# Moving semaphore clears, casts, a normalisation and two small loads in an eight-block transformer kernel

**Profiler page.** One profiled execution on the slowest core, in us unless ns is written; L12 is line 12 of the kernel. 1 busy time (PEld: TensorE's weight loads), 2 busy tenths in 40 slices (PEclk: granted clock), 3 DMA queues, 4 the chain that ended last, 5 costly groups with the idle time before them and its releaser, 6 DMA issues. The chain is left out here.

```text
span 1730.6 us, 23911 instructions
## 1 busy us (share of the span) xinstructions
PE 1359.7 (79%) x6594; PEld 1010.3 (58%) x6614; DVE 1427.6 (82%) x3181; ACT 936.4 (54%) x1951; POOL 559.0 (32%) x585
## 2 busy tenths in 40 slices
PE   3888448885999677366764881689999899988888
PEld 2444214444788543244623881578888788867776
DVE  5999778984887687699488899988999899878786
ACT  3477656662333163666425441368888788733433
POOL 0000014443110022200005123215777577766551
PEclk9899779997999867588886996899999999999999
DMA  5230020000000040355200100336888698888874
GB/s 216 91 125 13 0 79 1 0 0 1 1 1 0 3 146 1 97 195 170 80 1 0 50 25 18 110 101 200 246 247 248 220 266 257 248 240 248 243 232 156
DMA packets 92289, 197.96 MB, mean 114 GB/s; under 512 B 16040, under 2 KB 25384, under 8 KB 91312
## 3 DMA queue, kind: packets, MB, share of 16 engines
q1 hardware_dynamic: 65088, 105.82, 18.3%
q0 software_dynamic: 27120, 91.25, 18.2%
HBM read 181.30 MB, written 15.73 MB: 114 GB/s over the span
## 5 line engine op out<-in xcount | busy, mean ns | idle before, releaser
L2492 POOL DMA_INDIRECT L3f_gd<-rows,idx x160 | 191.6, 1198 | 192.0 <-DVE L3f_gd L2721 163.8
L2492 POOL DMA_INDIRECT L3f_gu<-in_L_ffn_e_up,idx x160 | 168.7, 1054 | 71.3 <-issue 47.2
L2560 PE MATMUL L3f_o_ps<-L3f_euh,L3f_ath 128*128 128x512 f32 x352 | 146.4, 416 | 22.9 <-DVE L3f_atl L2702 20.4
L2548 PE MATMUL L3f_h_ps<-L3f_xh,L3f_edh 128*128 128x512 f32 (+1 forms) x384 | 143.9, 375 | 6.7 <-DVE L3f_xl L2707 6.7
L1030 POOL TENSOR_TENSOR wgu<-L0f_hid,magic 128x1408 bf16<-128x1408 f32 x16 | 45.2, 2825 | 316.5 <-DVE L0f_hid L1101 316.5
L2548 PE MATMUL L3f_h_ps<-L3f_xh,L3f_edl 128*128 128x512 f32 (+1 forms) x384 | 143.4, 373 | 0.0
L2548 PE MATMUL L3f_h_ps<-L3f_xl,L3f_edh 128*128 128x512 f32 (+1 forms) x384 | 143.2, 373 | 0.0
L2532 PE MATMUL L3f_g_ps<-L3f_oh 128*128 128x128 f32 x704 | 100.3, 289 | 53.7 <-DVE L3f_oh L2689 47.9
L2560 PE MATMUL L3f_o_ps<-L3f_euh,L3f_atl 128*128 128x512 f32 x352 | 138.8, 394 | 0.0
L2560 PE MATMUL L3f_o_ps<-L3f_eul,L3f_ath 128*128 128x512 f32 x352 | 138.6, 394 | 0.0
L2532 PEld LDWEIGHTS L3f_g_ps<-L3f_oh 128*128 128x128 f32 x704 | 94.2, 200 | 64.2 <-issue 55.1
(11 more groups left out here) (583 smaller groups left out, 3733.3 us busy)
## 6 DMA issues: line engine op xcount, KB each, us to landing
L3f_eu<-in_L_ffn_e_up SPq DMA_DIRECT2D x96, 256.0 KB
L3f_ed<-in_L_ffn_e_down SPq DMA_DIRECT2D x96, 256.0 KB
L2x_ed<-in_L_ffn_e_down SPq DMA_DIRECT2D x32, 256.0 KB, 3.3
rows<-L2x_eo SPq DMA_DIRECT2D x32, 256.0 KB, 2.3
wgu<-in_L_ffn_w_gate_upT SPq DMA_DIRECT2D x4, 1408.0 KB, 8.2
X<-in_x SPq DMA_DIRECT2D x4, 1024.0 KB, 10.3
L0x_V<-in_ctxT SPq DMA_DIRECT2D x8, 512.0 KB, 4.1
L1f_C<-in_ctx SPq DMA_DIRECT2D x2, 2048.0 KB, 13.0
```

Source lines behind the costliest of these rows:

```text
L2492: pool.indirect_dma_start(buf[j % ND][:, :], None, table, bass.IndirectOffsetOnAxis(ap=idx[:, j:j + 1], axis=0)).then_inc(sem[j % ND], 16)
L2548: last = pe.matmul(h_ps[h][:, 0:cols], lhsT=w[h][:, c, :], rhs=x[:, c, 0:cols], start=(c == 0 and m == 0), stop=(c == DC - 1 and m == 2))
L2560: last = pe.matmul(o_ps[a][:, :], lhsT=w[h][:, a * P:(a + 1) * P], rhs=x[h][:, :], start=False, stop=False)
```

**Starting point.**

- median of 3 runs: 1729.82 us (1727.39 to 1730.53)
- profiled execution, its own time: 1732.33 us
- its span: 1730.6 us
- busy: TensorE matmul / weight load: 1359.7 / 1010.3 us
- busy: VectorE: 1427.6 us
- busy: ScalarE: 936.4 us
- busy: GpSimd: 559.0 us

**Computes.**

```python
x = x + tanh(g_xattn[0]) * wkv(w0, u0, layernorm(x), ctx)          # L0_xattn: decaying sums over time
x = x + tanh(g_ffn[0])   * bitnet(layernorm(x), W_gate_up, W_down) # L0_ffn: weights rounded to -1, 0, 1
x = x + tanh(g_xattn[1]) * linear_attention(layernorm(x), ctx, ...)
x = x + tanh(g_ffn[1])   * spline(layernorm(x), ...)
x = x + tanh(g_xattn[2]) * wkv(time_decay, time_first, layernorm(x), ctx)
x = x + tanh(g_ffn[2])   * top2_experts(layernorm(x), ...)
x = x + tanh(g_xattn[3]) * decay_attention(layernorm(x), ctx, ...) # ends in a layer norm of its own
x = x + tanh(g_ffn[3])   * retrieval(layernorm(x), Wq, keys, e_down, e_up)
```

**Patch.**

1. Ternary: TensorE's matmul stands ahead of the 58 clears.
2. L2x: `w` and `u` become `tw` and `tu`, tensors that span two stages; SP loads them at the end of its queue in L1f and waits for them there. The waits for them in L2x are gone. L1f has one semaphore more.
3. L3x: for the last three tiles instead of the last one, VectorE takes the statistics itself (`AT = NT - 3`), ScalarE's squares and GpSimd's means for them are gone, and the second half of `sims` is copied by VectorE.
4. L3r: the 24 clears stand behind TensorE's last pair. The casts of `at` to `I` are done by ScalarE (`places`, one instruction a tile, for the pair before), with the semaphore `places_kept` on which GpSimd and VectorE wait; ScalarE's loop is written out. The best 8 sums go straight to `FW`, which is clamped once at the end. `stat` keeps the negated mean times the root instead of the mean.
5. L3f: `xs` is made by ScalarE, between its two first `edh`. One clear more.

```diff
@@ -138,7 +138,7 @@
-def wkv_phase(nc, R, A, name, gate, w_name, u_name, KV=None, rows_dram=None, raw=None):
+def wkv_phase(nc, R, A, name, gate, w_name, u_name, KV=None, rows_dram=None, raw=None, wu=None):
@@ -158,7 +158,8 @@
     root = w2 if first else ph.sb("root", [P, NT])
-    w, u, a, eu, kb, lam, ntg = (ph.sb(n, [P, DC]) for n in ("w", "u", "a", "eu", "kb", "lam", "ntg"))
+    w, u = wu or (ph.sb("w", [P, DC]), ph.sb("u", [P, DC]))
+    a, eu, kb, lam, ntg = (ph.sb(n, [P, DC]) for n in ("a", "eu", "kb", "lam", "ntg"))
     V = [ph.sb(f"V{k}", [P, DC, T]) for k in range(3)]
@@ -238,11 +239,11 @@
             load_w(0)
-        sp.dma_start(w[:, :], A[w_name].rearrange("(c p) -> p c", p=P),
-                     allow_slow_non_contiguous=True).then_inc(wu_in, 16)
-        sp.dma_start(u[:, :], A[u_name].rearrange("(c p) -> p c", p=P),
-                     allow_slow_non_contiguous=True).then_inc(wu_in, 16)
         if first:
+            sp.dma_start(w[:, :], A[w_name].rearrange("(c p) -> p c", p=P),
+                         allow_slow_non_contiguous=True).then_inc(wu_in, 16)
+            sp.dma_start(u[:, :], A[u_name].rearrange("(c p) -> p c", p=P),
+                         allow_slow_non_contiguous=True).then_inc(wu_in, 16)
             load_w(1)
@@ -515,7 +516,6 @@
         else:
-            act.wait_ge(wu_in, 32)
             act.activation(w[:, :], w[:, :], ACT.Exp).then_inc(w_min, 1)
@@ -735,7 +735,6 @@
         else:
-            dve.wait_ge(wu_in, 32)
             dve.tensor_scalar(kb[:, :], u[:, :], SHIFT + 19.0, 83.0, ALU.max, ALU.min).then_inc(made, 1)
@@ -795,8 +794,8 @@
     def _(pe):
+        pe.matmul(s_ps[:, :], lhsT=R["ones"][:, :], rhs=sums[:, :], start=True, stop=True).then_inc(added, 1)
         ph.tidy(pe)
-        pe.matmul(s_ps[:, :], lhsT=R["ones"][:, :], rhs=sums[:, :], start=True, stop=True).then_inc(added, 1)
@@ -1405,7 +1404,7 @@
-def spline_phase(nc, R, A, gate, mean):
+def spline_phase(nc, R, A, gate, mean, tw, tu):
@@ -1459,6 +1458,7 @@
         ph.sem(n) for n in ("kept", "wsel", "summed", "copied", "turned", "turned_back", "mixed", "mixed_back", "proj"))
+    wu_in = ph.sem("wu_in")
     block = ph.start()
@@ -1478,6 +1478,10 @@
             sp.dma_start(w[:, :, :], A[n].rearrange("(c p) n -> p c n", p=P)).then_inc(w_in, 16)
+
+        for x, n in ((tw, "L2_xattn_time_decay"), (tu, "L2_xattn_time_first")):
+            sp.dma_start(x[:, :], A[n].rearrange("(c p) -> p c", p=P), allow_slow_non_contiguous=True).then_inc(wu_in, 16)
+        sp.wait_ge(wu_in, 32)
@@ -1973,7 +1977,7 @@
     X, stats = R["X"], R["stats"]
-    HT, EARLY, HD = NT // 2, 4, 4
+    HT, EARLY, HD, AT = NT // 2, 4, 4, NT - 3
     ident = R["ident"]
@@ -2001,7 +2005,7 @@
         pool.wait_ge(part_made, 1)
-        for t in range(NT - 1):
+        for t in range(AT):
             pool.wait_ge(x_ready, t + 1)
@@ -2069,15 +2073,11 @@
-        def copy_sims(h):
-            act.wait_ge(s_ready, h + 1)
-            act.activation(sims[:, h, :, :], s_ps[h], ACT.Copy).then_inc(sims_ready, 1)
-
         for t in range(EARLY):
...
         act.activation(hroot[:, :], stats[:, 0:EARLY, 2], ACT.Sqrt, scale=1.0 / D, bias=eps[:, 0:1]).then_inc(hroot_ready, 1)
-        for t in range(EARLY, NT - 1):
+        for t in range(EARLY, AT):
             square_x(t)
@@ -2087,16 +2087,15 @@
                 copy_query(0)
-            elif t == 12:
+            elif t == 11:
                 copy_query(1)
-            elif t == 13:
-                copy_sims(0)
-        copy_sims(1)
+        act.wait_ge(s_ready, 1)
+        act.activation(sims[:, 0, :, :], s_ps[0], ACT.Copy).then_inc(sims_ready, 1)
...
         n = row_stats(dve, stats, m[:, :], var[:, :], w1[:, :], w2[:, :], step, 0)
-        dve.memset(stats[:, 0:NT - 1, 5:6], 0.0)
+        dve.memset(stats[:, 0:AT, 5:6], 0.0)
         dve.wait_ge(step, n)
@@ -2136,7 +2135,7 @@
                 dve.wait_ge(xb_ready, t + 1)
-                if t < NT - 1:
+                if t < AT:
                     dve.scalar_tensor_tensor(X[:, t, :], z[h][:, :], w2[:, t:t + 1], X[:, t, :], ALU.mult, ALU.add,
@@ -2176,7 +2175,10 @@
         dve.wait_ge(x_ready, NT)
-        dve.bn_stats(stats[:, NT - 1, :], X[:, NT - 1, :])
+        for t in range(AT, NT):
+            dve.bn_stats(stats[:, t, :], X[:, t, :])
+        dve.wait_ge(s_ready, 2)
+        dve.tensor_copy(sims[:, 1, :, :], s_ps[1]).then_inc(sims_ready, 1)
@@ -2204,7 +2206,7 @@
     best, at = two("best", [P, 2 * HD, KB]), two("at", [P, 2 * HD, KB], U32)
-    sums, fin, pk = two("sums", [P, HD, KB, KB]), two("fin", [P, HD, KB]), two("pk", [P, HD, KB], U32)
+    sums, pk = two("sums", [P, HD, KB, KB]), two("pk", [P, HD, KB], U32)
     I, FW, PK = ph.sb("I", [P, 2, 2, S]), ph.sb("FW", [P, NT, S]), ph.sb("PK", [P, NT, S])
@@ -2218,6 +2220,7 @@
     best_ready, at_ready, sums_ready, fin_ready, pk_ready, kept = (ph.pair_sem(n) for n in ("best", "at", "sums", "fin", "pk", "kept"))
+    places_kept = ph.sem("places_kept")
     block = ph.start()
@@ -2242,6 +2245,7 @@
             pool.tensor_tensor(rank[:, 1, :, :], rank[:, 1, :, :], rank[:, 0, :, :], ALU.subtract).then_inc(found, 1)
+            pool.wait_ge(places_kept, 2 * i + 2)
             for j in range(2):
@@ -2252,7 +2256,6 @@
             pe.sem_inc(s, 4)
-        ph.tidy(pe)
         def pair(i, *regroup):
@@ -2281,6 +2284,7 @@
             pair(i, 2 * i < TG, False)
+        ph.tidy(pe)
@@ -2289,6 +2293,11 @@
+        def places(i, h):
+            act.wait_ge(at_ready, here(i, h))
+            act.activation(I[:, :, h, :].rearrange("p j (n k) -> p n j k", k=KB),
+                           at[h][:, :, :].rearrange("p (n two) k -> p n two k", two=2), ACT.Copy).then_inc(places_kept, 1)
+
         def pair(i, more):
@@ -2305,15 +2314,20 @@
                 act.activation(sims[h], s_ps[h][:, :, :], ACT.Copy).then_inc(sims_ready, 1)
+                act.wait_ge(found, FS * (i - 1))
+                places(i - 1, h)
...
         act.wait_ge(nm_ready, 1)
-        with act.Fori(1, NP - 1) as i:
+        for i in range(1, NP - 1):
             pair(i, True)
         pair(NP - 1, False)
+        act.wait_ge(found, FS * (NP - 1))
+        for h in range(2):
+            places(NP - 1, h)
@@ -2352,6 +2366,8 @@
                                   bh[:, :, 1, :].unsqueeze(2).to_broadcast([P, HD, KB, KB]), ALU.add).then_inc(sums_ready, 1)
+                if i:
+                    dve.wait_ge(places_kept, 2 * i + h - 1)
                 for n in range(2 * HD):
@@ -2360,19 +2376,15 @@
                 dve.wait_ge(at_ready, here(i, h))
-                ah = at[h][:, :, :].rearrange("p (n two) k -> p two n k", two=2)
-                for j in range(2):
-                    dve.tensor_copy(I[:, j, h, :].rearrange("p (n k) -> p n k", k=KB), ah[:, j, :, :])
                 for n in range(HD):
-                    last = dve.max(out=fin[h][:, n, :], in_=sums[h][:, n, :, :].rearrange("p a b -> p (a b)"))
+                    last = dve.max(out=FW[:, 2 * i + h, n * KB:(n + 1) * KB], in_=sums[h][:, n, :, :].rearrange("p a b -> p (a b)"))
                 last.then_inc(fin_ready, 1)
...
-                dve.tensor_scalar(FW[:, bass.ds(t, 1), :].rearrange("p a (n k) -> p (a n) k", k=KB), fin[h][:, :, :], 0.0, None, ALU.max)
                 for n in range(HD):
-                    last = dve.max_index(out=pk[h][:, n, :], in_max=fin[h][:, n, :], in_values=sums[h][:, n, :, :].rearrange("p a b -> p (a b)"))
+                    last = dve.max_index(out=pk[h][:, n, :], in_max=FW[:, t, n * KB:(n + 1) * KB], in_values=sums[h][:, n, :, :].rearrange("p a b -> p (a b)"))
                 last.then_inc(pk_ready, 1)
@@ -2383,12 +2395,14 @@
         link = linker(dve, chain)
+        dve.wait_ge(pk_ready, 2 * NP + 2)
+        link(dve.tensor_scalar(FW[:, :, :], FW[:, :, :], 0.0, None, ALU.max))
         link(dve.transpose(first[:, 1, :], FW[:, :, :].rearrange("p t s -> p (t s)")))
...
         link(dve.tensor_scalar(wts[:, :], FW[:, TG:NT, :].rearrange("p t s -> p (t s)"), tg[:, gate:gate + 1], None, ALU.mult))
-        for k, r in ((0, m), (1, rstd)):
+        for k, r in ((0, nm), (1, rstd)):
             link(dve.tensor_copy(stat[:, k, :], r[:, TG:NT]))
@@ -2662,8 +2676,10 @@
         up_high(0, 0)
-        for h in range(2):
-            down_high(h, h)
+        down_high(0, 0)
+        for t in range(NG):
+            act.activation(xs[:, t, :], X[:, TG + t, :], ACT.Identity, scale=stat[:, 1, t:t + 1], bias=stat[:, 0, t:t + 1]).then_inc(xs_ready, 1)
+        down_high(1, 1)
         for q in range(NQ):
@@ -2717,6 +2733,8 @@
                 return
+            if j == 0:
+                dve.wait_ge(xs_ready, NG)
             dve.wait_ge(gd_in[j % ND], 16 * (j // ND + 1))
@@ -2772,10 +2790,6 @@
         split_x(0)
-        for t in range(NG):
-            dve.tensor_scalar(xs[:, t, :], X[:, TG + t, :], stat[:, 0, t:t + 1], stat[:, 1, t:t + 1],
```

(7 more changed lines are left out.)

**Outcome.** The edit saved 1.0% of the run time.

The changed kernel took **1711.37 us** (median of 4 runs, 1708.83 to 1713.0), the kernel before 1730.17 beside it (1727.39 to 1731.88): ratio 0.9897, 95% interval 0.9884 to 0.991, so 1.0% faster. The forecast was 1712.2.

What follows compares the result with a forecast made beforehand. Stages run one behind another with barriers, so waits on each stage's own chain bound it, and VectorE bounds routing. Terms 6.8 + 3.2 - 0.2 + 2.1 + 3.7 + 2.0 = 17.6 us gave 1712.2 us, range 1708.5 to 1717.5.

Steps and rivals of the forecast that it cites:

- Ternary, 6.8: After L0x: TensorE's matmul goes ahead of the 58 clears and starts at about 195.9, gaining 6.8 us (6.4 to 7.0).
- L2x, 3.2: Start of L2x: with weights loaded a stage earlier, first transposes start at 712.0 to 712.1, not 715.29, gaining 3.2 us.
- Decay, -0.2: L3x: VectorE's copy out of PSUM takes 1.22 us against ScalarE's 1.02, a loss of 0.2 us (0 to 0.4).
- 0.17 by the page: L3x: loss of 0.17 us if the copy is priced by the Trainium skill's table, an estimate, instead of profile rows.
- The wait of 2.1 us goes.: Start of L3r: with clears behind routing, similarities come 2.6 us sooner and VectorE's 2.1 us wait for them goes.
- Casts, 3.7: L3r routing: casts and clamps off VectorE save 0.46 us per pair, times 8 pairs 3.7 us.
- start-to-start reading: L3r: casts and clamps priced by how long they delay the next instruction (0.16, 0.07 us), not by their own durations.
- Rival 1, TensorE's pace: L3r: casts of 0.6 us on ScalarE keep routing at TensorE's pace, only 0.1 us won per pair; 1715; chance 0.10.
- `xs`, 2.0: L3f: ScalarE makes xs while waiting for the second expert block; one-hot loop's third tile starts sooner, gaining 2.0 us (0.8 to 2.7).
- the rows agree: L3f: rows (0.54 us against 0.76) said to agree with the skill that VectorE runs an xs pass at two results a cycle.
- Rival 2, retrieval gives it back: Retrieval's third pass: pauses that follow the loads eat the 2 us earlier start; 1714 to 1717; chance 0.08.
- My sign of error: Prediction wrong if the retrieval stage changes its own length by more than 2 us besides.

**Why the prediction was right, and where it was not.**

- *Ternary, 6.8.* Right, and by the mechanism given. The matmul's move is worth 6.9 and VectorE's wait came out at 1.13 for the forecast 1.5. The stage gained 7.2, since the matmul is also 0.26 us shorter at the full clock, which the sum did not have.
- *L2x, 3.2.* Right, and by the mechanism given: the stall passed from the DMA to the clears; the run with the clears spread showed that they were the last thing. Average of the stage 122.87 with the part and the clears in front (6 executions), 126.2 without it (6): 3.35. The -4.10 of the first pair is 3.06 and scatter.
- *Decay, -0.2.* The stage itself -0.3, right; the copy took VectorE 1.22 us. The prediction's 0.17 by the page is a slip: the two prices that it quotes from the Trainium skill, "VectorE: DVE Perf Modes", 1.19 and 1.00, differ by 0.19. What the sum left out is TensorE: the later end of VectorE's copy lengthens its pause, and alone this cost 1.5 us in the next stage.
- *"The wait of 2.1 us goes."* **This step failed.** I moved the similarities 2.6 us earlier with the transposes, though two conditions stood in between. The copy of the turned tile stands behind `nm_ready` in ScalarE's queue, so the projections started only 1.5 us sooner in the stage (clears alone; 1.7 in the changed kernel) and not 2.6. And the pause of 5.2 us became two pauses, behind which TensorE ran at 1.2 GHz for longer. I had named the clock as a possible extra gain of one us, and it was a loss of over two: projections 10.36 instead of 7.97. Alone the move costs 0.8; in the changed kernel, with the decay part, it is worth 0.9, not 2.1.
- *Casts, 3.7.* Alone 3.07. The start-to-start reading was right: the changed kernel's loop repeats every 13.29 us (choose starts at 957.45 and 970.74) for the forecast 13.3, and a cast takes 0.25 for 0.3. Missing is the first pair's 0.56, which the wait that stayed took back. Rival 1, TensorE's pace, is refuted.
- *`xs`, 2.0.* Alone 2.41, in the changed kernel 1.69: right. The prediction's "the rows agree" holds for VectorE being the quicker (0.54 us against 0.76); the rows do not show two results a cycle.
- *Rival 2, retrieval gives it back:* the stage averages 645.8 us with `xs` moved (8) and 649.4 without (6). No sign of it, but with 12 us between the extremes it can't be refuted to 2 us. My sign of error (this stage changing by over 2 us besides) was badly chosen: one execution can't show it.

The six parts' own effects on the stages sum to -7.2 - 3.35 + 0.8 - 3.07 - 2.4 + 1.8 = -13.4 us (1.8: L3x 0.3, L3r 1.5), while the whole gave 17 to 19. In L3r the parts alone make -0.8 and together gave -2.83. That is 2.1 of the gap: 1.7 is the clears' change of sign (+0.8 to -0.9), and 0.4 is the decay part, which costs 1.1 there beside the casts (123.87 against 122.76) and not 1.5. `xs` gave 0.7 less in the whole than alone. The rest, some 2 to 4 us, lies in the stages that scatter and is not attributed.

The total came out because L3r's missing 3.0 us was made up by 0.4 in ternary and by L0f, L1x, L2x and L3f, to which the prediction gave nothing or less. As far as that was scatter of the first pair it was luck; for L0f and L1x it stays open. Right number, one wrong step.

**To carry to other kernels.**

Before crediting an engine for starting sooner, follow the item through every queue up to the waiting engine: a producer's early start is worth nothing behind another engine's wait. Where TensorE has pauses at a stage's start, list them before and after; a few throw-away transposes into a bank that is overwritten, or a copy ahead of an unrelated wait, gave 3 us here. Judge parts of 1 to 3 us by their stage, over several executions unless it repeats as closely as L3r did, and don't add singles: the clears' part changed its sign beside the decay part, which touches the same pause.
